# Two attention layers with routed and slot experts: set-up folded into the first iterations, padding rows zeroed ahead of the scatters, weight sets loaded behind the first gathers

### What is the reference?

```python
# x, ctx: 32 x 128 x 256; 16 heads of 16; mha(query, keys' source, values' source, ...)
# layer 0
x = x + tanh(g_xattn[0]) * mha(layernorm(x), ctx, ctx, w_q, w_k, w_v, w_o)
n = layernorm(x)
xn = layernorm(n) * gamma + beta                  # top-2 of 8 experts, hidden size 1024
tp, ti = top_k(softmax(xn @ Wg.T + bg), 2)
x = x + tanh(g_ffn[0]) * (n + sum_of_top2(weight * (gelu(xn @ W1 + b1) @ W2 + b2)))
# layer 1: attention with a bias for each key
x = x + tanh(g_xattn[1]) * mha(layernorm(x), ctx, ctx, Wq, Wk, Wv, Wo, bias=fside)
n = layernorm(x)
o = slot_query + mha(slot_query, n, n, d_Wq, d_Wk, d_Wv, d_Wo)   # 16 slots for each of 32 tiles
h = layernorm(o) * e_ln_g + e_ln_b
o = o + (silu(h @ e_W1 + b1) * silu(h @ e_Wg + bg)) @ e_W2 + b2  # each slot has its own weights
x = x + tanh(g_ffn[1]) * mha(n, o, o, c_Wq, c_Wk, c_Wv, c_Wo)
```

### What does the change do?

Set-up and the stages become one block. The loads are issued in a new order and waited for by several semaphores, the derived tables are made in steps k = 0 and k = 1 of attention 0, and so are the folded biases. In each step k of attention 0, 1 MB of zeros goes to rows 128 k to 128 k + 127 of all eight expert areas; the scatter of tile k waits for it, and the zero writes behind the counts are gone. The loads of the ring move from steps 0 and 1 to steps 4 and 5, those of the other weights to step 8, and the early weight sets of the slot experts from steps 0 to 3 to steps 3 to 6 of attention 1. VectorE makes the attention rows of k - 2 right behind the first maximum. GpSimd adds the output bias two steps later. The slot preparation on TensorE goes to the end of steps B + 2 and B + 3. In the routed experts the next unit is turned ahead of the matmuls of this one, and ScalarE and VectorE follow that order. In the slot experts queries and slot keys use other banks at other places, keys and values of the slots have a semaphore each, and the combine attention begins with scores in place of values. B is 32, C is 2, P is 128, E0 is 8.

```diff
+        xn_columns = xn.rearrange("p i d -> p (i d)")[:, 0:4 * P].rearrange("p (n t) -> p n t", n=4)
+
+        def folded(pe):
+            pe.wait_ge(setup_v, 4)
+            pe.wait_ge(ld_const, 16 * 5)
+            for c in range(C):
+                nc.tensor.matmul(ps[7][:, 0:D], xn_columns[:, c, :], w["o0"][:, c, :], start=c == 0, stop=c == C - 1)
+            for c in range(C):
+                last = nc.tensor.matmul(ps[7][:, D:D + E0], xn_columns[:, C + c, :], wg_sb[:, c, :],
+                                        start=c == 0, stop=c == C - 1)
+            last.then_inc(setup_p, 1)
+
+        def tables(dve):
+            dve.wait_ge(ld_const, 16 * 5)
+            nc.vector.tensor_copy(next_row[:, :], cv["first"])
+            nc.vector.tensor_tensor(bvm[:, :, :], col["cbv"][:, :, None].to_broadcast([P, C, 2]),
+                                    cv["parity"][:, None, :].to_broadcast([P, C, 2]), ALU.mult)
+            nc.vector.tensor_scalar(nbeta[:, :], col["beta"], -1.0, None, ALU.mult)
+            for n, name in ((1, "dbq"), (2, "cbq")):
+                nc.vector.tensor_scalar(qcol[:, n, :], col[name], QSCALE, None, ALU.mult)
+            for c in range(C):
+                nc.vector.tensor_scalar(xn_columns[:, C + c, :], ones[:, :], col["beta"][:, c:c + 1], None, ALU.mult)
+                last = nc.vector.tensor_scalar(xn_columns[:, c, :], ones[:, :], col["bv0"][:, c:c + 1], None, ALU.mult)
+            last.then_inc(setup_v, 1)
+            for j in range(4):
+                nc.vector.tensor_scalar(pick[:, j, :], ones[:, :], cv["pick"][:, j:j + 1], None, ALU.mult)
+            nc.vector.tensor_copy(both_rows[:, :], ones[:, :])
+            nc.vector.tensor_copy(before_r[:, :], cv["tri"])
+
+        def folded_rows(dve):
+            dve.wait_ge(setup_p, 1)
+            nc.vector.tensor_tensor(row["bo0"], ps[7][:, 0:D], row["bo0"], ALU.add).then_inc(setup_v, 1)
+            nc.vector.tensor_tensor(bg_sb[:, :], ps[7][:, D:D + E0], bg_sb[:, :], ALU.add).then_inc(setup_v, 1)
+            for c in range(C):
+                nc.vector.tensor_scalar(wg_sb[:, c, :], wg_sb[:, c, :], col["gamma"][:, c:c + 1], None, ALU.mult)
+            dve.wait_ge(setup_a, 1)
+            nc.vector.tensor_scalar(row["cbo"], row["cbo"], tg[:, 3:4], None, ALU.mult)
+            dve.wait_ge(setup_v, 5)
+            nc.vector.tensor_scalar(row["bo0"], row["bo0"], tg[:, 0:1], None, ALU.mult).then_inc(setup_v, 1)
...
-                    if A and 0 <= k < RING:
-                        sp.dma_start(ring_raw[:, k, :], a["w12"][k]).then_inc(ld_ring[k], 16)
-                    if A and k == RING:
+                    if A and 4 <= k < 4 + RING:
+                        sp.dma_start(ring_raw[:, k - 4, :], a["w12"][k - 4]).then_inc(ld_ring[k - 4], 16)
+                    if A and k == 8:
                         sp.dma_start(w_sb[:, 4:].rearrange("p n c d -> p (n c d)"), a["weights"][:, 4 * C * D:])\
                             .then_inc(ld_w, 16)
-                    if not A and 0 <= k < EARLY_SETS:
-                        sp.dma_start(set_at(k).rearrange("p e f -> p (e f)"), a["wset"][k]).then_inc(ld_set[k], 16)
-                    if not A and k == EARLY_SETS:
+                    if not A and 3 <= k < 3 + EARLY_SETS:
+                        sp.dma_start(set_at(k - 3).rearrange("p e f -> p (e f)"), a["wset"][k - 3]).then_inc(ld_set[k - 3], 16)
+                    if not A and k == 3 + EARLY_SETS:
                         sp.dma_start(dead[:, 0:12 * P], a["slots"]).then_inc(ld_slots, 16)
...
+                    if A and valid(k):
+                        before(sp, zeroed[k % 2], dma_at(k - 2, k % 2) if k >= 2 else 0)
+                        sp.dma_start(xs_dram[0:DUMP, :].rearrange("(e r) d -> r e d", e=E0)[k * P:(k + 1) * P],
+                                     zero[:, None, :].to_broadcast([P, E0, D])).then_inc(zeroed[k % 2], 16)
...
+                if A:
+                    pe.wait_ge(ld_first, 32)
+                    pe.wait_ge(ld_kv, 16)
+                else:
+                    pe.wait_ge(ld_w, 16)
                 for k in steps:
...
-                    if A and k == B + 2:
-                        pe.wait_ge(ld_prep, 48)
-                        for m in range(C):
-                            for c in range(C):
-                                last = nc.tensor.matmul(ps[2][:, m * NS:(m + 1) * NS], prep_w[:, 0, c, m * P:(m + 1) * P],
-                                                        slotT[:, c, :], start=c == 0, stop=c == C - 1)
-                        last.then_inc(prep_p, 1)
-                    if A and k == B + 3:
-                        pe.wait_ge(prep_v, 3)
-                        for c in range(C):
-                            for m in range(C):
-                                last = nc.tensor.matmul(ps[1][:, c * D + m * P:c * D + (m + 1) * P],
-                                                        prep_w[:, 1, m, c * P:(c + 1) * P],
-                                                        qbd[:, m, :, :].rearrange("p h s -> p (h s)"), start=True, stop=True)
-                        last.then_inc(prep_p, 1)
-                        for m in range(C):
-                            last = nc.tensor.matmul(ps[2][:, m:m + 1], qbd[:, m, :, :].rearrange("p h s -> p (h s)"),
-                                                    col["dbk"][:, m:m + 1], start=True, stop=True)
...
+                        if A and k == -1:
+                            pe.wait_ge(ld_q, 16)
...
+                    if A and k == 0:
+                        folded(pe)
...
+                    if valid(out_i):
+                        dve.wait_ge(o_p.sem, o_p.at(out_i, "avT"))
+                        avT = ps[7].rearrange("p (h e d) -> p h e d", h=H, e=2)
+                        nc.vector.reciprocal(rden, avT[:, :, 1, 0]).then_inc(out_v.sem, 1)
+                        dve.wait_ge(out_v.sem, out_v.at(out_i, "den"))
+                        before(dve, o_p.sem, o_p.at(out_i - 1, "aT"))
+                        nc.vector.tensor_tensor(att, avT[:, :, 0, :], rden[:, :, None].to_broadcast([P, H, DH]),
+                                                ALU.mult).then_inc(out_v.sem, 1)
...
-                    if valid(out_i):
-                        dve.wait_ge(o_p.sem, o_p.at(out_i, "avT"))
-                        avT = ps[7].rearrange("p (h e d) -> p h e d", h=H, e=2)
-                        nc.vector.reciprocal(rden, avT[:, :, 1, 0]).then_inc(out_v.sem, 1)
...
+                    if A and k == 1:
+                        folded_rows(dve)
...
-                    if A and valid(k + 1):
-                        pool.wait_ge(ln_v.sem, ln_v.at(k + 1, "xh"))
-                        nc.gpsimd.tensor_tensor(x_all[:, k + 2], x_all[:, k + 2], row["bo0"], ALU.add).then_inc(bias_g.sem, 1)
...
+                    if A and valid(k - 1):
+                        if k == 1:
+                            pool.wait_ge(setup_v, 7)
+                        pool.wait_ge(ln_v.sem, ln_v.at(k - 1, "xh"))
+                        nc.gpsimd.tensor_tensor(x_all[:, k], x_all[:, k], row["bo0"], ALU.add).then_inc(bias_g.sem, 1)
...
-                        if k == 4:
-                            pool.wait_ge(zeroed, 16)
+                        pool.wait_ge(zeroed[k % 2], dma_at(k - 4, k % 2))
...
-                sp.wait_ge(route_v.sem, route_v.at(0, "rows"))
-                rows = nc.values_load_multi_w_load_instructions(next_i[0:1, 0:E0], engines=[sp.engine],
-                                                                min_val=0, max_val=DUMP)[1]
-                for e in range(E0):
-                    sp.dma_start(xs_dram[bass.ds(rows[e], P), :], zero[:, :])\
-                        .then_inc(tails, 16)
...
-                nc.vector.tensor_copy(next_i[:, :], next_row[0:1, :]).then_inc(s, 1)
-                nc.vector.tensor_copy(cnt_w, cnt).then_inc(s, 1)
...
-                sp.wait_ge(tails, 16 * E0)
+                sp.wait_ge(zero_dump, 16)
...
+                    if ok(j + 1):
+                        turned(j + 1)
...
-                    if ok(j + 1):
-                        turned(j + 1)
...
-                        if mat == 1:
-                            for i, bank in zip(tile_pairs[t][:2], (7, 4)):
-                                queries_out(act, i, bank)
+                        if mat == 1 and t + 1 < T:
+                            queries_out(act, EARLY_PAIRS + 3 * t, 1)
+                            queries_out(act, EARLY_PAIRS + 3 * t + 1, 4)
...
-                pe.wait_ge(m1_last["kv"].sem, m1_last["kv"].at(B // 8 - 1, "kv"))
                 pe.wait_ge(q_a.sem, q_a.at(N - 1, "q"))
+                scores(0)
+                pe.wait_ge(m1_last["kv"].sem, m1_last["kv"].at(B // 8 - 1, "v"))
                 values(0)
-                scores(0)
                 for i in range(N + 1):
...
-                pool.wait_ge(m1_last["kv"].sem, m1_last["kv"].at(B // 8 - 1, "kv"))
```

(113 more changed lines are left out.)

127 lines of the change are left out of this document (48 added, 79 removed).

### What does the profiler show before the change?

How to read it: one execution, slowest core, us unless ns; L and a number is a source line. 1 busy time by engine, 2 the same in 40 slices (tenths; PEclk the granted TensorE clock), 3 DMA queues, 4 the chain that set the end, 5 groups by cost and what they waited for, 6 DMA issues and landing times.

```text
span 1517.3 us, 39433 instructions
## 1 busy us (share of the span) xinstructions
PE 1394.2 (92%) x14238; PEld 1171.2 (77%) x14238; DVE 901.6 (59%) x2581; ACT 756.1 (50%) x1731; POOL 378.8 (25%) x478
## 2 busy tenths in 40 slices
PE   4999999995799999999999968999999999789888
PEld 3888888884688888888888857888888887544476
DVE  3678888875455555454555535777777776312177
ACT  1566666651445555555555524555555554322244
POOL 1244444433012303031230013334333421000031
PEclk9999999995899999999999988999999999999999
DMA  5311111114121212122121126111111110399612
GB/s 174 126 58 54 54 57 58 52 47 173 60 88 39 95 36 98 36 99 91 40 94 36 43 98 237 45 44 48 54 44 44 44 40 12 146 425 422 238 43 70
DMA packets 62151, 142.67 MB, mean 94 GB/s; under 512 B 8592, under 2 KB 52624, under 8 KB 57360
## 3 DMA queue, kind: packets, MB, share of 16 engines
q1 hardware_dynamic: 54960, 110.79, 20.5%
q0 software_dynamic: 7008, 29.37, 5.5%
HBM read 112.87 MB, written 27.26 MB: 92 GB/s over the span
## 4 chain that ended last, share of the span: by engine, by line
PE 77%; DVE 15%; ACT 3%; issue 2%; DMA 1%; SPq 0%; POOL 0%; DVEq 0%; ACTq 0%
PE ps L1167 13%; PE ps L1150 7%; PE psS L469 5%; PE ps L631 4%; PE psS L1150 4%; PE psT L478 3%; PE psT L1150 3%; DVE arena L829 3%; DVE arena L765 2%; PE ps L524 2%; PE ps L573 2%; PE ps L586 2%; PE ps L1342 2%; PE ps L528 2%; PE ps L598 2%
## 5 line engine op out<-in xcount | busy, mean ns | idle before, releaser
L1185 ACT ACTIVATE arena<-arena 128x512 f32<-128x512 f32 x142 | 89.7, 632 | 193.7 <-DVE arena L1224 193.7
L478 PE MATMUL psT<-arena 32*128 32x128 f32 x2048 | 149.9, 285 | 0.0
L1167 PE MATMUL ps<-ring_hi,hT_hi 128*128 x568 | 144.8, 293 | 0.4 <-ACT hT_hi L1180 0.4
L469 PE MATMUL psS<-arena 32*128 32x256 f32 x1024 | 141.9, 395 | 1.2 <-ACT arena L698 0.7
L1167 PE MATMUL ps<-ring_lo,hT_hi 128*128 x568 | 139.2, 283 | 0.0
L1231 DVE SCALAR_TENSOR_TENSOR xT_lo<-psS,col_sb,arena 128x128 fp32r<-128x128 f32 x142 | 43.3, 346 | 156.5 <-ACT arena L1196 156.5
L829 DVE TENSOR_REDUCE arena<-psS 128x8 f32<-128x1024 f32 x64 | 78.4, 1225 | 91.0 <-PE psS L469 91.0
L478 PEld LDWEIGHTS psT<-arena 32*128 32x128 f32 x2048 | 125.4, 188 | 0.7 <-issue 0.7
L1167 PEld LDWEIGHTS ps<-ring_hi,hT_hi 128*128 128x128 f32 x568 | 108.4, 191 | 0.7 <-issue 0.7
L1167 PEld LDWEIGHTS ps<-ring_lo,hT_hi 128*128 128x128 f32 x568 | 108.8, 192 | 0.0
L469 PEld LDWEIGHTS psS<-arena 32*128 32x128 f32 x1024 | 94.8, 190 | 14.2 <-issue 12.1
(11 more groups left out here) (284 smaller groups left out, 3695.9 us busy)
## 6 DMA issues: line engine op xcount, KB each, us to landing
arena<-wset_dram SPq DMA_DIRECT2D x24, 2048.0 KB, 10.2
arena<-w_dram POOLq DMA_DIRECT2D x6, 2048.0 KB, 8.8
arena<-xs_rows SPq DMA_DIRECT2D x71, 128.0 KB, 2.0
ys_rows<-arena SPq DMA_DIRECT2D x71, 128.0 KB, 1.7
arena<-ctxT_dram SPq DMA_DIRECT2D x64, 128.0 KB, 2.1
x_all<-x_dram SPq DMA_DIRECT2D x32, 128.0 KB, 2.0
arena<-w_dram SPq DMA_DIRECT2D x2, 2048.0 KB, 8.5
arena<-b_dram SPq DMA_DIRECT2D x1, 4096.0 KB, 12.8
```

What stands on the lines that cost most here:

```text
L469: last = nc.tensor.matmul(psS[:, b, c * D:(c + 1) * D], qT[p, k % 3, c, :], kbd[p, k % 3, c, :, :], start=A, stop=A or c == 1, skip_group_ ...
L478: nc.tensor.matmul(psT[:, b, j * P:(j + 1) * P], kbd[p, (k - 1) % 3, c, par, :], qT[p, (k - 1) % 3, c, :], start=j == 0, stop=False, skip_ ...
L1167: last = nc.tensor.matmul(ps[5][:, 0:D], hp[:, f, :], wp[:, bass.ds(ring[j - 1], 1), o:o + D], start=n == 0 and f == 0 and wp is ring_hi, ...
L1185: nc.scalar.activation(v, v, ACT.Gelu).then_inc(ge_a.sem, 1)
```

### What were the times without the change?

| | us |
|---|---|
| median of 3 runs | 1515.77 |
| lowest, highest | 1513.64, 1518.74 |
| profiled execution, its own time | 1519.14 |
| span of its trace | 1517.3 |
| TensorE busy, share of span | 1394.2, 92% |
| VectorE busy | 901.6, 59% |
| ScalarE busy | 756.1, 50% |
| GpSimd busy | 378.8, 25% |
| zero rows written by L974, 8 of 128 KB | 373.97 to 377.95 |
| all gathers of expert rows, median to landing | 2.8 |

### What was expected?

The prediction took TensorE to bound the long stages, busy 108.09 of 112 us in the steady second attention. Its terms, 8 + 3.5 + 2.5 + 3 + 4 + 6 + 1 + 2 - 2 = 28 us, gave 1488 us, between 1475 and 1500 us.

### Did it help?

The kernel now needs 3.5% less time.

| | before | after |
|---|---|---|
| median, us | 1514.7 (1512.21 to 1518.74) | 1460.59 (1456.94 to 1464.2) |
| ratio | | 0.9651, 95% interval 0.963 to 0.9672 |
| span of the trace, us | 1517.3 | 1459.4 |
| TensorE busy, us | 1394.2 | 1359.3 |
| written to HBM, MB | 27.26 | 59.77 |

What follows compares the result with a forecast made beforehand.

Steps and rivals of the forecast that it cites:

- start: Kernel start: first key matmul near 8 instead of 18.80, folded matmuls costing some 2 us in the first iterations; gain 8 us.
- end of attention 0 and seam to the experts, without zero writes' cost: Seam to the first experts: last scatter replaces padding writes as the wait, 3.5 us; slot preparation leaves the path, 2.5 us.
- zero writes in attention 0: First attention: 32 MB of zero writes, 1 MB an iteration, where queues have room outside two ring loads; 2 us lost.
- earlier turn in the routed experts: Seam to the first experts: turning the second unit early gives 3 us.
- gathers without weight sets beside them: Seam to the second attention: a gather took 7.14 us beside a 2 MB weight set, against a 2.8 us median; gain 4 us.
- VectorE's order in both attentions: Both attentions: attention rows leave VectorE ahead of mixing and statistics; 0.1 us in each of 64 iterations makes 6 us.
- slot experts: Slot experts: held by DMA, 411 GB/s at a share of 1.01; their new order gives 1 us.
- combine: Last stage: putting scores ahead of values gives 2 us.
- The step on attention: Both attentions: TensorE has only 3.9 of 112 us idle to give back; VectorE's earlier attention rows give 6 us.
- The step on the slot experts: Slot experts: DMA holds the stage at 411 GB/s, share 1.01, so the new order gives only 1 us.
- The step on the routed experts: Routed experts: turning the second unit early gives 3 us; no other gain was listed for this stage.
- The way to a slower kernel: First attention: zero writes delay context loads and scatters over 1 us in each of 32 iterations, reordering gives nothing; about 1525 us.

### Why was the prediction wrong?

It named the right direction and most of the places, but the sum was half of what was measured: 28 us forecast, 54 us by the medians and 57.9 us between the spans. Two terms were far too small, and one had the wrong sign.

| term of the sum | forecast, us | measured in the traces, us |
|---|---|---|
| start | 8 | 11.9 |
| end of attention 0 and seam to the experts, without zero writes' cost | 3.5 + 2.5 | 7.3 |
| zero writes in attention 0 | -2 | -2.4 |
| earlier turn in the routed experts | 3 | -2.3 |
| gathers without weight sets beside them | 4 | 4.5 |
| VectorE's order in both attentions | 6 | 20.2 and 0 |
| slot experts | 1 | 17.5 |
| combine | 2 | 1.1 |

**Main cause.** Two reorderings that take waits away from TensorE made 38 of the 58 us; the forecast gave them 7 us, 6 for both attentions and 1 for the slot experts. In attention 1, making the attention rows on VectorE ahead of mixing and statistics took the period of a tile from 11.75 to 11.11 us. With this order alone in the kernel before, the period was 11.11 us and the kernel took 1497.8 us in place of 1514.4 us. In the slot experts, the new places of the query blocks and slot keys took the period of a group from 30.4 to 25.9 us. With this part alone, the reordered combine included, the kernel took 1496.6 us in place of 1514.4 us. The two single runs make 34 us by their medians.

**The step on attention, mis-sized.** The forecast bounded the gain by TensorE's idle time, 3.9 of 112 us, which is 0.4 us a tile, and then took 0.1 us a tile without a reason. What held the period was the chain: 3.3 us of it lay on VectorE, among them 1.6 us of work that the next matmuls did not need. When that stood behind the attention rows, the period fell by 0.65 us, more than the 0.42 us that had been idle, since the same 157 matmuls also showed 11.11 busy us in place of 11.34. Most of that difference lies at the wait itself: two matmuls ahead of it are on record for 0.38 us, and where nothing waits the next two start 0.22 us behind them. The Trainium skill says, in "Perfetto Trace Analysis", section "Tensor Engine Instruction (MATMUL, LD_WEIGHTS)", that the profiler estimates the end of a matmul from its size and so shows a model, not a measurement; by that rule idle time is no strict bound on what TensorE can give back, and these traces agree with the 0.23 us. In attention 0 the same order gave nothing: 9.88 us with it and without it. There TensorE waited for VectorE only 0.4 us in 200 us, where in attention 1 it had waited 0.4 us in every tile.

**The step on the slot experts, wrong.** The forecast read "DMA share 1.01, 411 GB/s" as "held by DMA" and left 1 us for the new order, which gave 17.5 us. The chain had no wait for a weight set in that stage. The rate was about that of TensorE's own use, 12.6 MB in 30.4 us or 414 GB/s, and each set lay ready 11 us or more before its first matmul. A full queue says that the loader is busy, not that it is waited for. What held a group were TensorE's short waits for ScalarE and VectorE, 2.1 us of the 4.5, and 3.4 us in a group at the lower level of the granted clock, which cost about 1.7 us more (an estimate: half of 3.4 us). Both were gone in the changed kernel. Which of the moved blocks took them away was not isolated. The forecast's limit was real all the same, only further off: at 25.9 us a group TensorE uses 485 GB/s and the queue delivers 419 to 430. The gain was paid from the sets that already lay on the chip, whose lead shrank to 0.1 us at the last of 24 sets. With more groups of slots the period would go back to some 29 to 30 us (an estimate: 12.6 MB at 430 to 419 GB/s).

**The step on the routed experts, wrong in sign.** A gain of 3 us at the first unit was forecast; the steady part was taken as unchanged. Both parts of it moved by 20 us or more, against each other. Each of the 71 units became 0.29 us shorter (6.99 to 6.70 us, 20 us in all). But the rows of the next unit are now wanted earlier, while their load is still issued behind the store of the unit before; when it meets the 2 MB load of new expert weights it lands after 7.3 to 9.8 us, and TensorE stands still. Such loads took 7.1 to 8.0 us in the kernel before too, but were issued in time. Six such waits, 14.9 us, and the lower clock behind five of them made these units 25.3 us too long. With the row loads issued one unit earlier the changed kernel took 1437.6 us, and no unit was broken. So 23 us of what the change has to give are still lost in it. A unit became shorter with all three engines' new order together. TensorE's part alone, with the expert's register and the rows loaded early, made a unit 7.1 us, and the kernel took 1521.1 us in place of 1512.7 us. VectorE then wrote the split rows 0.7 us behind the end of the second matmuls, where in the changed kernel it wrote them 2.9 us ahead of it. That this lateness is the cause fits the traces, but the other two engines' part alone was not run.

**The steps on start and seams, right but small.** The first key matmuls start at 6.92 us, not near 8. Of the 2 us that were set aside for the folded bias matmuls little was needed: with the padding put back, so without zero writes, attention 0 took 321.4 us from the first key matmul to the last tile's second maximum, where the kernel before took 320.8. Writing the padding ahead takes 5.4 us from the seam and gives 2.4 us back in attention 0: with the padding put back the kernel took 1462.3 us beside 1460.6, and 3 us more up to the first unit's rows in the traces, a difference that the times of the runs do not separate. The seam might have given more, had not a scatter met the 4 MB bias load (10.2 us to landing beside it, 2.5 us for those ahead of it); no run moved that load.

**The way to a slower kernel** that was named, zero writes holding back loads and scatters by over 1 us in each step, did not happen: they cost 0.07 us a step.

### What carries over to other kernels?

Bound a reordering by the waits that the chain of the steady state passes through, not by the idle share of the busiest engine. Call a stage held by DMA only when the chain waits for a transfer; if it does not, compare how far ahead of its use each load lands with how much faster the stage is to become. When work on one engine is moved forward, look at who feeds it: a load that was issued in time for the old place can be late for the new one, and the loss shows as a few long periods among many short ones. Where one engine feeds another within a unit, change the order of both together: in attention VectorE's part alone gave all of the gain, but in the routed experts TensorE's part alone made the kernel slower.

### What did the runs show of the hardware that was not expected?

- A wait of 4.0 us on TensorE cost its unit 6.0 us: the granted clock was 0.56 over the next 3.3 us, and six matmuls took 2.84 us in place of 1.38.
- TensorE's clock can fall without a long pause. In the slot experts of the kernel before, three waits of 0.2 to 0.7 us within 4 us stood ahead of 3.4 us at the lower level, once in each of the three periods between groups of slots.
- A conversion of 128 x 2 numbers on VectorE took 170 ns alone. It met a GpSimd addition of 0.72 us in 26 of 32 tiles, began up to 0.53 us behind its start, and ended 22 to 30 ns behind its end every time; where it began near its start it took 632 to 716 ns. The Trainium skill, "SBUF — State Buffer", section "SBUF: two separate sides", says that VectorE in its two-port modes and GpSimd share a port pair that one of them holds for a whole instruction. The timeline agrees with that. It did not set the period here: with it, but without zero writes, the period was 9.88 us.
- A register load on TensorE's queue cost nothing in the order of the kernel before (6.99 us a unit with it early or late), and 0.6 to 0.7 us a unit where it stood behind a wait that ended late (7.77 us against 7.11 us with it early).
- 32 MB of zeros, written 1 MB at a time beside the loads of attention 0, brought its DMA share from 0.17 to 0.49 and its period from 9.88 to 9.95 us.
